# Attention 1: keys on the partitions, sums from columns of ones, another split and order of the work

## The edit

- The scores lie with (head of a pair, key) on the partitions and queries on the free axis. The probabilities are then the stationary operand of the product with the values, and are not turned. The mask is one bound per partition.
- The values carry two further columns of ones (times 1 + 1e-8) for each pair of heads, so the same product gives the sums; DVE takes the reciprocals of 16 columns and scales 256 context columns instead of 1024 probabilities. The context is turned instead.
- ACT writes the spread keys directly from PSUM with a scale and bias per partition for each head of the pair, adds the bias of the values to the turned context, and standardises the rows that go to the router of experts 1 (after the second routed sum). The bias of the output is one more product on PE. DVE centres and scales delta with gamma, and adds it to the rows.
- The context, already split into high and low in attention 0, is stored to DRAM there (four transfers per tile) and loaded in attention 1.
- The constants of attention 1 are loaded during experts 0.
- The pipeline has seven lags, and each of the four engine queues another order.

```diff
...
+            def store_context(t):
+                for k, part in enumerate((kv_hi, kv_lo)):
+                    for c in range(DC):
+                        sp.dma_start(context_dram[:, bass.ds((t * 2 + k) * D + c * P, P)]
+                                     .rearrange("p (b s) -> p b s", b=NB), part[:, c, 0::3, :]).then_inc(kv_out, 16)
...
+                if not (isinstance(t, int) and t == 0):
+                    store_context(t - 1)
...
+                if not (isinstance(t, int) and t == 0):
+                    act.wait_ge(kv_out, 64 * t)
...
+            later.load(sp)
...
+    LAGS = 7
+    STRIDE = STRIP + 2
...
-        score = [ps(f"score{r}") for r in range(STRIPS)]
...
+        score = ctx.enter_context(nc.psum_tensor("a1_score", [P, STRIPS, 512], F32))
...
+            tiles = lambda n: tuple(n - l if 0 <= n - l < NT else None for l in range(LAGS + 1))
+            first = LAGS + (NT - LAGS) % 2
+            for n in range(first):
+                iteration(tiles(n), n % 2)
+            with engine.Fori(0, (NT - first) // 2) as half:
+                for k in range(first, first + 2):
+                    iteration(tuple(half * 2 + (k - l) for l in range(LAGS + 1)), k % 2)
+            for n in range(NT, NT + LAGS - 1):
+                iteration(tiles(n), n % 2)
...
+                pool.memset(vz[j * S:(j + 1) * S, :, :, STRIP + j], 1.0 + 1e-8).then_inc(p_const, 1)
...
+            def iteration(g, odd):
+                if g[5] is not None:
+                    root_d(g[5])
+                if g[3] is not None:
+                    add_beta(g[3])
+                if g[2] is not None:
+                    root_x(g[2])
+                if g[5] is not None:
+                    root_y(g[5])
+                if g[0] is not None:
+                    gather(g[0])
...
+            def value(t, odd):
+                pe.wait_ge(a_q, last(1, t, 1))
+                pe.wait_ge(a_kz, last(1, t, 1))
+                for b in range(NB):
+                    for j in range(2):
+                        i = mm3(proj[j * S:(j + 1) * S, b * P:(b + 1) * P],
+                                lambda c, i: cT[:, odd, i, c, b * S:(b + 1) * S],
+                                lambda c, i: wv[i][:, c * D + j * P:c * D + (j + 1) * P])
+                i.then_inc(e_v, 1)
...
+            def scores(t):
+                pe.wait_ge(a_q, last(1, t, 1))
+                pe.wait_ge(a_kz, last(1, t, 1))
+                if not (isinstance(t, int) and t == 0):
+                    pe.wait_ge(v_cap, last(2, t - 1, 2))
+                for b in range(NB):
                     for h in range(DC):
-                        for b in range(NB):
...
+                        for r in range(STRIPS):
+                            strip = slice(r * STRIP, (r + 1) * STRIP)
+                            i = pe.matmul(score[:, r, (b * DC + h) * S:(b * DC + h + 1) * S], kz[strip, h, b, :, :],
+                                          qT[strip, h, b * S:(b + 1) * S], start=True, stop=True)
+                i.then_inc(e_sc, 1)
...
+            def weigh(t, b):
+                pe.wait_ge(a_exp, last(2, t, b + 1))
+                if b == 0:
+                    pe.wait_ge(a_v, last(1, t, 1))
+                    if not (isinstance(t, int) and t == 0):
+                        pe.wait_ge(v_norm, last(2, t - 1, 2))
                 for h in range(DC):
-                    i = pe.matmul(outp[:, 0:D], cxT[:, h, :], wo[:, h, :], start=(h == 0), stop=(h == DC - 1))
+                    for r in range(STRIPS):
+                        m = h * STRIPS + r
+                        i = pe.matmul(outp[b * S:(b + 1) * S, m * STRIDE:(m + 1) * STRIDE], E[:, b, r, h, :],
+                                      vz[:, b, m, :], start=True, stop=True)
+                i.then_inc(e_pv, 1)
...
+            def turn_context(t):
+                pe.wait_ge(v_norm, last(2, t, 2))
+                if not (isinstance(t, int) and t == 0):
+                    pe.wait_ge(v_d, last(2, t - 1, 1))
+                for h in range(DC):
+                    i = pe.transpose(fin[:, h * P:(h + 1) * P], cx[:, h * P:(h + 1) * P], ident[:, :])
+                i.then_inc(e_ct, 1)
...
+            def iteration(g, odd):
+                if g[6] is not None:
+                    turn_y(g[6], (v_xlo, g[3]), (v_ylo, g[7]), (v_log, g[7]))
+                if g[3] is not None:
+                    query_key(g[3], (odd + 3) % 2)
+                if g[4] is not None:
+                    weigh(g[4], 0)
+                    weigh(g[4], 1)
+                if g[6] is not None:
+                    route(g[6], (v_ylo, g[6]), (v_log, g[7]), (v_xlo, g[3]))
+                if g[3] is not None:
+                    scores(g[3])
+                if g[4] is not None:
+                    turn_context(g[4])
+                if g[2] is not None:
+                    turn_x(g[2], (v_log, g[6]), (v_ylo, g[6]), (v_xlo, g[3]))
+                if g[3] is not None:
+                    value(g[3], (odd + 3) % 2)
+                if g[4] is not None:
+                    result(g[4])
...
+            def cap(t, b):
+                dve.wait_ge(e_sc, last(1, t, 1))
+                if not (isinstance(t, int) and t == 0):
+                    dve.wait_ge(e_pv, last(2, t - 1, b + 1))
+                dve.tensor_scalar(E[:, b, :, :, :].rearrange("p r h q -> p r (h q)"),
+                                  score[:, :, b * DC * S:(b + 1) * DC * S], -LIMIT / SCALE1,
+                                  bound[:, bass.ds(t * NB + b, 1)], ALU.max, ALU.min).then_inc(v_cap, 1)
...
+            def normalize(t):
+                dve.wait_ge(e_pv, last(2, t, 2))
+                parts = outp[:, 0:DC * STRIPS * STRIDE].rearrange("p (m n) -> p m n", n=STRIDE)
+                dve.reciprocal(total[:, :, :], parts[:, :, STRIP:]).then_inc(v_norm, 1)
+                dve.wait_ge(v_norm, last(2, t, 1))
+                if not (isinstance(t, int) and t == 0):
+                    dve.wait_ge(e_ct, last(1, t - 1, 1))
+                dve.tensor_tensor(cx[:, :].rearrange("p (m j d) -> p m j d", j=2, d=HD1),
+                                  parts[:, :, 0:STRIP].rearrange("p m (j d) -> p m j d", j=2),
+                                  total[:, :, :].unsqueeze(3).broadcast_to([P, DC * STRIPS, 2, HD1]),
+                                  ALU.mult).then_inc(v_norm, 1)
...
+            def center(t):
+                dve.wait_ge(v_std, last(2, t, 2))
+                dve.scalar_tensor_tensor(out=delta[:, :], in0=fin[:, D:2 * D], scalar=mv[:, 1, 0:1], in1=k1.gamma[:, :],
+                                         op0=ALU.subtract, op1=ALU.mult).then_inc(v_d, 1)
...
+            def add_delta(t):
+                dve.wait_ge(v_d, last(2, t, 1))
+                dve.wait_ge(p_rd, last(2, t, 2))
+                dve.wait_ge(p_beta, last(1, t, 1))
+                dve.scalar_tensor_tensor(out=row(t), in0=delta[:, :], scalar=rstd[:, 1:2], in1=row(t), op0=ALU.mult,
+                                         op1=ALU.add).then_inc(v_d, 1)
...
+            def iteration(g, odd):
+                if g[6] is not None:
+                    low_y(g[6])
+                if g[5] is not None:
+                    add_delta(g[5])
+                if g[4] is not None:
+                    normalize(g[4])
+                if g[5] is not None:
+                    moments_y(g[5])
+                if g[6] is not None:
+                    keep_logits(g[6])
+                if g[2] is not None:
+                    standard_x(g[2])
+                if g[1] is not None:
+                    add_row(g[1], 0)
+                if g[3] is not None:
+                    cap(g[3], 0)
+                if g[0] is not None:
+                    fetch(g[0])
+                if g[1] is not None:
+                    add_row(g[1], 1)
+                if g[2] is not None:
+                    low_x(g[2])
+                if g[3] is not None:
+                    cap(g[3], 1)
+                if g[4] is not None:
+                    moments_d(g[4])
+                    center(g[4])
+                if g[1] is not None:
+                    moments_x(g[1])
...
+            def standard_y(t):
+                act.wait_ge(p_ry, last(3, t, 3))
+                if not (isinstance(t, int) and t == 0):
+                    act.wait_ge(e_y, last(1, t - 1, 1))
+                act.activation(yn[:, :], row(t), ACT.Identity, bias=shift[:, 2:3], scale=rstd[:, 2:3]).then_inc(a_sy, 1)
...
+            def keep_key(t):
+                act.wait_ge(e_qk, last(1, t, 1))
+                if not (isinstance(t, int) and t == 0):
+                    act.wait_ge(e_sc, last(1, t - 1, 1))
+                for h in range(DC):
+                    for j in range(2):
+                        i = act.activation(kz[:, h, :, j, :], proj[:, D + h * P:D + (h + 1) * P]
+                                           .rearrange("p (b s) -> p b s", b=NB), ACT.Identity,
```

(180 more changed lines are left out.)

489 lines of the change are left out of this document (134 added, 355 removed).

## The program it belongs to

```python
x2 = x1 + tanh(g_ffn[0]) * (two routed rows of experts 0, weighted)
hs = layernorm(x2)
q = proj(hs, Wq, bq); k = proj(ctx, Wk, bk); v = proj(ctx, Wv, bv)       # 16 heads x 16
scores = clip(q @ k.T / sqrt(16), -50, 50)
scores = where(attend, scores, -50)
probs = softmax(scores)
probs = probs / (probs.sum(-1) + 1e-8)
delta = clip(residual_scale, 0, 0.3) * (merge(probs @ v) @ Wo.T + bo)
delta = (delta - mean) / sqrt(var + 1e-5) * ln_gamma + ln_beta
x3 = x2 + tanh(g_xattn[1]) * delta
logits = layernorm(x3) @ gate_w.T                                        # 12 experts
```

## Where the time went without the edit

| what | value |
|---|---|
| median of 3 runs | 2099.93 us (2099.3 to 2100.37) |
| profiled execution, its own time | 2097.94 us |
| its span | 2096.1 us |
| mean granted TensorE clock | 0.948 |
| PE busy | 1773.0 us (85%) |
| DVE busy | 1376.9 us (66%) |
| ACT busy | 1089.6 us (52%) |
| POOL busy | 1062.8 us (51%) |

### Profiler output for the unedited kernel

How to read it: one execution, slowest core, us unless ns; L and a number is a source line. 1 busy time by engine, 2 the same in 40 slices (tenths; PEclk the granted TensorE clock), 3 DMA queues, 4 the chain that set the end, 5 groups by cost and what they waited for, 6 DMA issues and landing times. The chain is left out here.

```text
span 2096.1 us, 48009 instructions
## 1 busy us (share of the span) xinstructions
PE 1773.0 (85%) x13414; PEld 1273.5 (61%) x13415; DVE 1376.9 (66%) x2920; ACT 1089.6 (52%) x3153; POOL 1062.8 (51%) x1492
## 2 busy tenths in 40 slices
PE   3199999999999999998888899988177777777399
PEld 1077777777777777776445555555155655555276
DVE  4677777777787777776534444444278888886543
ACT  3477777777777777776542222222044444443133
POOL 3177776777777677773001111111188888886000
PEclk9599999999999999999999999999689999998699
DMA  4200000000000000010521111111321111110011
GB/s 151 69 16 28 28 28 28 23 18 28 28 28 28 27 22 20 28 50 18 183 73 45 50 50 50 50 50 45 58 52 40 40 40 40 40 40 17 13 38 38
DMA packets 107205, 89.83 MB, mean 43 GB/s; under 512 B 50465, under 2 KB 97569, under 8 KB 107169
## 3 DMA queue, kind: packets, MB, share of 16 engines
q1 hardware_dynamic: 100640, 71.54, 11.8%
q0 software_dynamic: 6528, 17.83, 3.2%
HBM read 67.31 MB, written 22.02 MB: 43 GB/s over the span
## 5 line engine op out<-in xcount | busy, mean ns | idle before, releaser
L1303 POOL DMA_INDIRECT e_rows<-y,e_now x72 | 68.3, 949 | 395.6 <-DVE e_now L1437 395.3
L946 ACT ACTIVATE score<-score,nb,rqT 128x128 f32<-128x128 f32 x512 | 224.3, 449 | 1.3 <-DVE nb L774 1.3
L420 POOL TENSOR_TENSOR q<-q 128x512 f32<-128x512 f32 x128 | 159.2, 1277 | 20.7 <-DVE q L752 20.7
L791 DVE TENSOR_TENSOR attnT_lo<-outp,attnT_hi 128x512 f16<-128x512 f32 x128 | 87.8, 686 | 104.9 <-ACT attnT_hi L960 104.9
L1416 ACT ACTIVATE e_iThi<-e_turn_i 128x512 f16<-128x512 f32 x72 | 43.0, 597 | 217.5 <-PE e_turn_i L1361 217.5
L1446 DVE TENSOR_TENSOR e_iTlo<-e_turn_i,e_iThi 128x512 f16<-128x512 f32 x72 | 49.8, 692 | 158.5 <-ACT e_iThi L1416 158.5
L622 PE MATMUL outp<-wo_hi,attnT_hi 128*128 128x256 f16 x512 | 140.6, 275 | 1.4 <-DVE attnT_lo L791 1.4
L622 PE MATMUL outp<-wo_lo,attnT_hi 128*128 128x256 f16 x512 | 140.2, 274 | 0.0
L622 PE MATMUL outp<-wo_hi,attnT_lo 128*128 128x256 f16 x512 | 140.2, 274 | 0.0
L589 PE MATMUL score<-kT,qT 128*128 128x128 f32 x1024 | 135.2, 275 | 0.0
L612 PE MATMUL outp<-PT,v 128*128 128x256 f32 x512 | 131.9, 380 | 3.8 <-DVE attnT_lo L791 3.8
(11 more groups left out here) (323 smaller groups left out, 5824.6 us busy)
## 6 DMA issues: line engine op xcount, KB each, us to landing
sorted<-e_result SPq DMA_DIRECT2D x72, 128.0 KB, 1.7
split_b_stage<-in_e_w SPq DMA_DIRECT2D x16, 512.0 KB, 4.3
a_ctx<-in_ctxT SPq DMA_DIRECT2D x64, 128.0 KB, 2.4
raw<-rope_tables SPq DMA_DIRECT2D x192, 32.0 KB, 2.0
xt<-in_x SPq DMA_DIRECT2D x32, 128.0 KB, 2.2
ctx<-in_ctxT SPq DMA_DIRECT2D x32, 128.0 KB, 2.1
rope_tables<-table SPq DMA_DIRECT2D x4, 1024.0 KB, 4.5
xres<-in_x SPq DMA_DIRECT2D x32, 128.0 KB, 2.1
```

What stands on the lines that cost most here:

```text
L420: pool.tensor_tensor(y, y, z, ALU.add).then_inc(po_add, 1)
L791: dve.tensor_tensor(attnT[1][:, part, w // 2, :], outp[:, :].rearrange("p (h s) -> p h s", h=2 * GROUP), attnT[0][:, part, w // 2, :], ALU ...
L946: i = act.activation(part, part, ACT.Exp, bias=nb[:, w % 2, m:m + 1], scale=rqT[:, w // 2, pair:pair + 1], accum_out=es[:, w % 2, m:m + 1])
L1303: pool.indirect_dma_start(rows[:, k, :], None, y1, bass.IndirectOffsetOnAxis(ap=now[:, k:k + 1], axis=0)).then_inc(rows_in[k], 16)
```

## A guess before measuring

The prediction took DVE's work plus waits in attention 1's loop of cap, exp, normalise, turn and weigh to bound the kernel. Its terms: 2100 - 130 (period) - 18 (constants) + 6 (filling and draining) = 1958 us, between 1926 and 1994.

## Timing with the edit

Change in run time: -6.2%.

The changed kernel takes 1968.7 us (median of 4 runs, 1963.71 to 1971.24), the kernel before 2099.61 us in the same comparison. The ratio is 0.9382, 95% interval 0.9362 to 0.9402.

What follows compares the result with a forecast made beforehand.

Steps and rivals of the forecast that it cites:

- Work per engine: Attention 1, per tile: DVE should fall to about 7 us, POOL to 5.5, and ACT grow little, to about 6.
- What bounded the old kernel: Attention 1: the 12.87 us period is DVE's work plus waits in the loop of cap, exp, normalise, turn and weigh.
- The new period: Attention 1: 8.8 us per tile, set by a loop over engines, saving 32 x 4.07 = 130 us.
- the forecast loop: Attention 1: second exp, key and query evictions, scores, turned context, x, second cap, exp; 7 us work, about 1 us handovers.
- The constants: Start of attention 1: DVE waits 20.27 us for constants; loading them earlier, in the expert stage, gives about 18 us.
- Filling and draining: Pipeline of attention 1: seven lags instead of four cost about 6 us in filling and draining.
- The way to a slower kernel: New order makes each engine wait for the next within one iteration: 13.6 us per tile, about 2112 us; slower 0.04.

## Review

### Why the prediction held in its total and missed in its steps

The main cause of the 131 us is a shorter period in attention 1: 9.30 us per tile for 12.87, 110.6 us over 31 intervals. A further 17.5 us are the shorter wait for constants at the stage's start, of which experts 0, where they are now loaded, pays 3.1 us back. The period fell for two reasons. The queues of VectorE (DVE) and GpSimd (POOL) became shorter at once: with work taken from both in the kernel before, the period fell from 12.87 to 11.16 us, and with work taken from one of them only to 12.30 or 12.74 us. And TensorE now has other work while ScalarE (ACT) copies queries and keys out: with that work moved behind the scores, TensorE stood 2.3 us per tile there, and the kernel was slower than before.

**Work per engine: right.** The forecast was about 7 us per tile for DVE, 5.5 for POOL and 6 for ACT; the trace has 6.8, 5.3 and 5.6.

**What bounded the old kernel: wrong step.** The prediction put the old period down to DVE's work and the waits around the division. With the sums and the division of the probabilities left out of the kernel before, DVE lost 4 us per tile, but the period only went from 12.87 to 12.30 us and the time fell by 17 us (one run). With three elementwise operations, 2.7 us per tile, taken from POOL instead, it fell by 5 us. With both it fell by 56 us (one run), to 11.16 us per tile. Some of that surplus is the clock, 1.00 with both cuts for 0.90 and 0.92; among periods wholly at the full clock the two single cuts add up to 0.77 us and both at once give 1.52 us. So two chains of nearly the same length stood side by side. Their waits in the kernel before, 1650 to 1850 us (us in total, times, longest):

```profile
PE a_turnP L1775 <- DVE a_E L1922: 39.9, 21, 2.6
...
POOL a_rstd L1649 <- DVE a_mv L1894: 17.4, 28, 0.8
```

TensorE stands 2.6 us for the divided probabilities, the larger wait; POOL stands 0.8 us at most, but its 10.7 us of work leave it only 2.2 us per tile, so its turn comes next as soon as the division is gone. The larger wait told where to look, and not what its removal is worth.

**The rest of the gain.** From these 11.16 us, with work taken from both queues, to 9.30 us in the changed kernel, TensorE's work falls from 9.1 to 8.4 us per tile (busy shares 163.30 and 181.03 of 200 us) and its standing from 2.05 to 0.88 us. That is 0.7 us of work and 1.2 us of standing per tile, 22 and 36 us over 31 intervals. By the diff the work lost is that of the turns of P and the narrower scores; with the context load started a tile earlier and the full clock it is 8.1 us. The standing is a matter of order, layout and lags together; how much each gives wasn't measured.

**The new period: right in kind, missed by 0.5 us, since another loop closes it.** The forecast was 8.8 us, by a loop over exponentials, evictions and caps. The trace of the changed kernel shows another one. TensorE, the load of the context from DRAM and ACT, within one iteration:

```profile
1703.25 0.22 PE L1715 MATMUL a_proj<-a_wv_hi,a_cT 128*64 128x128 f16 x1
...
1705.99 0.23 PE L1715 MATMUL a_proj<-a_xThi,a_wq_hi 128*128 128x128 f16 x1 [0.62 <-DMA a_cT<-context_parts]
...
1703.84 9.46 SPq L1621 DMA_DIRECT2D a_cT<-context_parts  x2
...
1707.54 0.63 ACT L2006 ACTIVATE a_qT<-a_proj,a_bq 128x128 f32<-128x128 f32 x2 [1.07 <-PE a_proj L1715]
1708.06 1.51 ACT L2016 ACTIVATE a_kz<-a_proj,a_key_bias,a_key_scale 128x128 f32<-128x128 f32 x4
...
1709.66 1.12 PE L1766 MATMUL a_score<-a_qT,a_kz 32*128 32x64 f32 x32
...
1712.39 0.22 PE L1715 MATMUL a_proj<-a_wv_hi,a_cT 128*64 128x128 f16 x1
```

The value products of a tile end at 1703.47 us; the load of the next context is issued at 1703.84 us and lands 2.1 us later (the median of these loads), TensorE starts query and key at 1705.99 us (0.62 us late), ACT evicts (copies out) queries and keys from 1707.54 to 1709.57 us, the scores run from 1709.66 us, and the next value products end at 1712.61 us: 9.14 us, close to the mean period of 9.30. The load goes into one of two buffers but waits for the tile just before, so the second buffer gives no lead. With the load waiting for the tile two back, the period was 8.42 us and the time 25 us less. That is below the 8.8 us at which the forecast loop was priced, so this loop was also sized too long, and it is luck that 8.8 lies so near 9.30. The Trainium skill, page "DMA: Bandwidth & Descriptors", section "Rules for kernel authors", advises to issue a DMA early, compute, and wait on its semaphore late. The traces agree: 0.62 us of standing per tile was gone once the load had a tile of lead.

**The constants: right in size, wrong in cause for more than half.** The forecast was 18 us from loading them earlier; DVE's gap at the stage's start fell by 17.5 us, from 20.3 to 2.7. With the changed kernel's constants loaded at the stage's start again, the gap was 10.6 us. So the earlier load is 7.9 us of it, and about 10 us came without it. The likely reason is the mask, one bound per partition and so 32 KB for 1024 KB: the last of the constants landed 9.9 us sooner after the stage's start. Even the 7.9 us are not a gain in time. In that run experts 0, without the loads, took 3.8 us less and the filling of the pipeline 2.6 us less, which leaves 1.5 us; the end of attention 0, which the load doesn't touch, varies by 3 us over the kernels. Its time was 10 us longer, and the periods make up most of that: 9.55 us for 9.30, at a granted clock of 0.93 for 0.97, and equal (9.23 and 9.24 us) where the clock was full.

**Filling and draining: missed.** The forecast was 6 us more for seven lags. From DVE's first scaling of a constant (beta) to the first tile's delta or centring the kernel before took 39.4 us and the changed one takes 37.1, and the drain is 1.7 us shorter: that is 3.9 us less, though the pipeline has more lags. A lag is an iteration of 9.30 us now and was one of 12.87; whether that is the reason wasn't measured.

**How the parts met in the total.** Of the forecast 142 us, 131 came. The period gave 19 us less than forecast (110.6 for 130), filling and draining 10 us more (3.9 gained where 6 was to be lost), and the rest 2 us less (experts 0 3.1 us longer, attention 0 1.9 us shorter, the gap 0.5 us short of its 18). So 1958 us was forecast and 1968.7 us measured. That the total came so near is partly luck: the miss in filling and draining made up for half of the miss in the period.

**The way to a slower kernel: real, and undersized.** The forecast had a poor order at 13.6 us per tile and 2112 us. With the scores put ahead of weighing and routing, the changed kernel took 2201.87 us (one run), above the 2092.16 us of the kernel before on the same chip. In the changed kernel, 2.1 us of weighing and routing cover the time in which ACT copies queries and keys out. Without the cover TensorE stood 2.3 us once per tile, and its granted clock was 0.59 over the stage. The period was 16.8 us: of the 7.5 us over 9.30, 2.5 us are standing and 5.0 us are TensorE's work at the lower clock. By the standing alone the period would be about 11.8 us (an estimate, 9.30 + 2.5), under the forecast 13.6; what the forecast lacked is the fall of the clock.

### What to carry to other kernels

The longest wait of a stage shows one chain; before its removal is priced, the second fullest queue has to be cut as well, in thought or in a run: here 17 and 5 us alone were 56 us together, a part of it the clock. A gap that closes at a stage's start is time won only as far as the first result comes earlier: here 7.9 us of gap were about 1.5 us of time. A double buffer is only one if the load's wait names the tile that used the same buffer. In a pipeline of in-order queues, put work that is ready between a product and the one that needs its eviction.

### What the runs showed of the hardware that was not expected

One misplaced wait of 2.3 us per tile went with a granted clock of 0.59 over the stage, from its beginning (0.59 in 1520 to 1600 us), while the kernel before, with waits of up to 2.6 us, held 0.92. In the slow stage the clock was full (1.00 in 1798 to 1801 us) while TensorE did the last key products and waited for ACT, and at the lower level (0.50 in 1802 to 1814 us) once the scores had begun, with TensorE busy 10.99 of 12 us. The next iteration did the same. TensorE was busy 80% of the time in the slow stretch and 77% in the kernel before, so neither the busy share nor the longest wait tells the two apart here; what does stays open. The Trainium skill, page "TensorE: Matmul & The Clock Gate", section "HAM oscillation — how this bites in real kernels", tells of a kernel whose TensorE falls back to the lower clock in each iteration as it waits for a load. The trace agrees that it comes once per iteration with the wait: here the wait is for ACT, and the score products behind it take 1.98 us for 1.12.

With work taken from both queues of the kernel before, TensorE was busy only 82% and the clock was 1.00. There it stood in short pieces, 0.7 us at the longest, where the kernel before had 2.6 us in one.

The clock also moves the changed kernel's own time: with the constants loaded at the stage's start it was 0.93 in 1520 to 1780 us and the period 9.55 us, in the changed kernel 0.97 and 9.30 us, with the same queues in that stretch. With the context load a tile earlier it was 1.00 and the period 8.42 us.
